# Last stage of a four-stage kernel: the feed-forward norm turned to tokens on partitions, and a fixed place for TensorE's instruction blocks

## Chip, cores and metric

The kernel runs on one core of one Trainium2 chip. The metric is the device time of one launch, in microseconds; the time before is the median of three runs.

## What is computed

The program is a chain of four attention-like and feed-forward stages. The change touches only the last one, a small transformer with its own six layers over 16 sequences of 256 tokens and 128 features (in the kernel: `NSEQ, SEQ = 16, 256`). Cut to what matters:

```python
DEPTH, HEADS, DIM_HEAD, WINDOW = 6, 16, 64, 32
def attn_layer(x, Wqkv, qs, ksc, Wo):
    q, k, v = split(x @ Wqkv, 3)            # 128 -> 3 x 1024
    q = l2norm(q) * qs; k = l2norm(k) * ksc
    q, k = rotated(q), rotated(k)
    return local_attention(q, k, v) @ Wo    # windows of 32, keys of two windows
def ffn_layer(x, g, bln, W1, b1, W2, b2):
    mu = x.mean(-1, keepdims=True)
    var = ((x - mu) ** 2).mean(-1, keepdims=True)
    xn = (x - mu) / jnp.sqrt(var + 1e-05) * g + bln
    ...                                     # gated GELU, 128 -> 2 x 341 -> 128
for i in range(DEPTH):
    x = attn_layer(shift_tokens(x), ...) + x
    x = ffn_layer(shift_tokens(x), ...) + x
```

## The kernel before

The last stage is the method `L3f`. A turn `u` is one sequence in one layer, so there are N = 96 turns; `for i in range(-4, N // 2 + 3)` writes one pair of turns at a time, 48 pairs with real work. For each engine a function (`pe`, `act`, `dve`, `pool`, and `sp` for the DMA queue) holds a list of calls written out by hand: the order of the calls in the list is the order of the instructions on that engine, for turns at different steps (the list for pair i mixes turns 2i-1 to 2i+5). Between engines only semaphores order the work. The state `Z` lies with features on partitions and tokens along the free axis.

A turn on TensorE (`pe`): `project` (line 2626) makes queries, keys and values, 12 matmuls of 512 columns; VectorE and ScalarE scale queries and keys to unit length (`squared` 2835, `sums` 3019, `length` 2843 and 2845, `norm` 3036), GpSimd rotates them (lines 3219, 3228, 3236); `turn_qk` (2639) transposes them, `scores` (2655) makes two calls of 64 small matmuls, VectorE and ScalarE do the softmax, `turn_p` (2668) transposes it, `values` (2682) multiplies by the values in two calls of 32, and `project_out` (2694) goes back to 128 features; `residual` (3088) adds that to `Z`. Every second turn the feed-forward part of a pair follows: `ffn_gate` (2720), `ffn_up` (2727), `ffn_out` (2736). An fp32 matmul that is no transpose leaves two records in the trace, a transpose one.

Between `residual` and the feed-forward part stands the norm that the change rewrites. Before, it keeps features on partitions and takes sums over partitions by matmul: `centre` (2701) multiplies `Z` by `cmat` (identity minus 1/128), `centred` (ACT, 2903) squares the result, `variance` (2707) multiplies the squares by `mean` (all 1/128), `root` (ACT, 2911 and 2913) makes Ln and Exp over 128x256 elements, `normal` (DVE, 3095) multiplies, `affine` (ACT, 2924) applies gain and bias and writes `fn`, the input of the feed-forward part. `turn_p` of the next turn waits for `normal`, since both use the same PSUM bank:

```python
elif u:
    p.wait_ge(*fn_n.at(u - 1))
```

A wait stands either in an instruction or, where an instruction has more than one, as an instruction of its own in the engine's stream. `load_wo` fetches the next layer's output weights once the last turn of a layer has used the old ones.

## Time and profile before

| what | us |
|---|---|
| median of 3 runs | 4657.62 |
| lowest and highest of them | 4648.66, 4662.08 |
| span of the profiled execution | 4655.4 |
| TensorE busy in it | 4360.4 |
| VectorE busy | 3703.2 |
| GpSimd busy | 3648.6 |
| ScalarE busy | 3238.4 |

The span runs from the first to the last instruction of the profiled execution; a time of its own beside the span is not given for it, and the median of the unprofiled runs lies 2.2 us above the span. PE is TensorE's matmul row, PEld its weight loads, DVE VectorE, ACT ScalarE, POOL GpSimd, SP the engine that issues DMAs. "Idle before" an instruction names the engine and line that released it; "issue" means that the profile shows nothing it waited for. The ends of matmuls are modelled, so a busy duration overlaps the next matmul by some 0.16 us and the distance between two starts is the real price. The last stage's first `scores` starts at 1487.0 us of the span and the last at 4593.7.

### The profile page before, as it was taken

The page shows a single profiled execution, that of the slowest core. Times are in us where ns is not written, and L with a number is a line of the kernel's source. Part 1 is how long each engine was busy: PE and PEld are TensorE (multiplying, and loading weights), DVE is VectorE, ACT ScalarE, POOL GpSimd, SP SyncE. Part 2 cuts the span into 40 slices and gives each one's busy share as a digit, 9 for nine tenths or more (in the row PEclk, how much of TensorE's full clock was granted, in tenths as well). Part 3 has the DMA queues.
Part 4 walks back from the last instruction along what each step waited for, and adds up shares of the span by engine and source line. Part 5 has one row for each costly group of instructions (what it writes and reads, how often), then busy time and mean ns, then how long its engine had stood idle before and what let it go on. Part 6 is the DMA issues. An engine that isn't in the chain of part 4 may idle for free.

```text
span 4655.4 us, 137933 instructions
## 1 busy us (share of the span) xinstructions
PE 4360.4 (94%) x56640; PEld 2936.9 (63%) x56640; DVE 3703.2 (80%) x5128; ACT 3238.4 (70%) x6002; POOL 3648.6 (78%) x1951
## 2 busy tenths in 40 slices
PE   7889899978887999999999999999999999999998
PEld 4556688854443666666666666666666666666665
DVE  6874476759997888888888788888888788878885
ACT  4666655657774777777777777777777777777775
POOL 2223344469997999988999899989999898989993
PEclk9999999989998999999999999999999999999999
DMA  2000000023331222322233322323223222322222
GB/s 81 2 2 2 2 1 1 1 110 146 146 146 57 67 63 61 80 65 66 58 70 74 71 63 61 79 66 69 58 67 76 69 64 60 78 68 66 59 68 53
DMA packets 164376, 290.47 MB, mean 62 GB/s; under 512 B 44063, under 2 KB 61350, under 8 KB 159654
## 3 DMA queue, kind: packets, MB, share of 16 engines
q1 hardware_dynamic: 162310, 281.40, 23.2%
q8 instruction: 452, 7.41, 0.7%
q14 instruction: 174, 1.43, 0.1%
q10 hardware_dynamic: 1440, 0.24, 0.0%
HBM read 90.16 MB, written 2.62 MB: 20 GB/s over the span
## 4 chain that ended last, share of the span: by engine, by line
PE 57%; issue 4%; DVE 4%; DMA 2%; ACT 1%; SPq 1%; POOL 0%; DVEq 0%; ACTq 0%
PE ps L2626 19%; PE ps L2682 7%; PE ps L2639 7%; PE ps L2694 7%; PE ps L2655 5%; PE ps L2668 3%; PE ps L2720 3%; PE ps L2736 3%; PE ps L2727 3%; DMA L3f_vw<-L3f_v 2%; DVE L3f_ss L3019 1%; PE ps L2701 1%; PE ps L2707 1%; DVE L3f_raw L3036 1%; SPq L2472 1%
## 5 line engine op out<-in xcount | busy, mean ns | idle before, releaser
L3219 POOL TENSOR_TENSOR L3f_t<-L3f_raw,L3f_rot 128x1024 f32<-128x1024 f32 x384 | 1085.3, 2826 | 246.4 <-DVE L3f_raw L3036 242.8
L2626 PE MATMUL ps<-L3f_wqkv,all_z 128*128 128x512 f32 x2304 | 1154.1, 607 | 11.2 <-DVE L3f_raw L3036 8.8
L3236 POOL TENSOR_TENSOR L3f_raw<-L3f_raw,L3f_t 128x1024 f32<-128x1024 f32 x384 | 911.9, 2375 | 7.5
L3228 POOL TENSOR_TENSOR L3f_raw<-L3f_raw,L3f_rot 128x1024 f32<-128x1024 f32 x384 | 909.0, 2367 | 7.5
L2835 ACT ACTIVATE L3f_sqr<-ps 128x512 f32<-128x512 f32 x768 | 453.1, 595 | 295.8 <-PE ps L2626 292.4
L3036 DVE TENSOR_TENSOR L3f_raw<-ps,L3f_ri 128x512 f32<-128x512 f32 x768 | 498.7, 686 | 163.5 <-ACT L3f_ri L2845 154.4
L3019 DVE TENSOR_REDUCE L3f_ss<-L3f_sqr 128x8 f32<-128x512 f32 x768 | 515.6, 679 | 115.6 <-ACT L3f_sqr L2835 112.3
L2639 PEld LDWEIGHTS ps<-all_ident,L3f_raw 128*128 128x128 f32 x3072 | 363.3, 141 | 307.8 <-issue 270.3
L2626 PEld LDWEIGHTS ps<-L3f_wqkv,all_z 128*128 128x128 f32 x2304 | 395.8, 192 | 234.8 <-issue 180.2
L2639 PE MATMUL ps<-all_ident,L3f_raw 128*128 128x128 f32 x3072 | 474.5, 277 | 9.4 <-POOL L3f_raw L3236 3.7
L2682 PEld LDWEIGHTS ps<-L3f_pT,L3f_vw 128*64 128x64 f32 x12288 | 375.3, 138 | 97.0 <-issue 78.6
L2682 PE MATMUL ps<-L3f_pT,L3f_vw 128*64 128x64 f32 x12288 | 401.8, 224 | 6.5 <-ACT L3f_pT L2886 6.5
L2886 ACT ACTIVATE L3f_pT<-ps 64x1024 f32<-64x1024 f32 x384 | 388.9, 1013 | 13.6 <-PE ps L2668 7.6
L2694 PE MATMUL ps<-L3f_oT,L3f_wo 128*128 128x256 f32 x1536 | 356.2, 386 | 20.4 <-DMA L3f_wo<-in_L_ffn_Wo 17.6
L3080 DVE TENSOR_TENSOR L3f_sm<-L3f_sm,L3f_sl 128x1024 f32<-128x1024 f32 x192 | 349.8, 1822 | 0.1
L2694 PEld LDWEIGHTS ps<-L3f_oT,L3f_wo 128*128 128x128 f32 x1536 | 293.4, 194 | 82.1 <-issue 32.1
L2869 ACT ACTIVATE L3f_kT<-ps 128x512 f32<-128x512 f32 x384 | 228.2, 594 | 165.1 <-PE ps L2639 159.9
L2655 PE MATMUL ps<-L3f_kT,L3f_qT 64*32 64x64 f32 x24576 | 301.0, 226 | 33.0 <-issue 32.8
L2655 PEld LDWEIGHTS ps<-L3f_kT,L3f_qT 64*32 64x32 f32 x24576 | 264.6, 105 | 98.3 <-issue 80.9
L2895 ACT ACTIVATE L3f_oT<-ps 128x1024 f32<-128x1024 f32 x192 | 196.9, 1025 | 185.4 <-PE ps L2682 185.4
L2346 POOL TENSOR_TENSOR L3a_db_x<-L3a_dx,L3a_Bs 128x1024 f32<-128x1024 f32 x128 | 300.2, 2369 | 1.6 <-DMA L3a_Bs<-L3a_rows 1.4
L3046 DVE TENSOR_TENSOR ps<-ps,L3f_lmaskb 128x1024 f32<-128x1024 f32 x192 | 235.5, 1226 | 69.2 <-PE ps L2655 67.9
(332 smaller groups left out, 8632.4 us busy)
## 6 DMA issues: line engine op xcount, KB each, us to landing
L3f_vw<-L3f_v SPq DMA_DIRECT2D x1344, 128.0 KB, 2.4
L3a_Bs<-L3a_rows SPq DMA_DIRECT2D x16, 2048.0 KB, 7.1
L3a_Cs<-L3a_rows SPq DMA_DIRECT2D x16, 2048.0 KB, 11.7
L3f_vw<-L3f_v SPq DMA_DIRECT2D x192, 64.0 KB
L3f_wqkv<-in_L_ffn_Wqkv SPq DMA_DIRECT2D x24, 256.0 KB, 4.3
L3f_wqkv<-in_L_ffn_Wqkv SPq DMA_DIRECT2D x6, 512.0 KB, 4.2
L3f_wo<-in_L_ffn_Wo SPq DMA_DIRECT2D x48, 64.0 KB, 2.4
out<-all_x SPq DMA_DIRECT2D x8, 256.0 KB, 3.2
```

The source lines that it names most:

```text
L2626: p.matmul(PS[:, j % 3, :], Z[:, u % NSEQ, t * P:t * P + P], w, start=True, stop=True).then_inc(proj.sem)
L2639: mm = p.transpose(PS[:, 3, c * P:c * P + P], raw[:, t, (4 * g + c) * P:(4 * g + c + 1) * P], ident[:, :])
L2655: mm = p.matmul(PS[w * WIN:(w + 1) * WIN, 6 + h, a * KEYS:(a + 1) * KEYS], qT[r, t, a, w * WIN:(w + 1) * WIN], kT[r, a, t * P + w * WIN:t ...
L2682: mm = p.matmul(PS[to, 4 + c // 2, (c % 2) * 2 * P + w * HD:(c % 2) * 2 * P + (w + 1) * HD], vw[:, u % 2, t * NW + w, a * HD:(a + 1) * HD] ...
L2694: mm = p.matmul(PS[:, 4, 0:SEQ], wo[:, c, h, :], oT[:, :, c, :, h, :], start=(c + h == 0), stop=(c + h == PAIRS // 2))
L2835: a.activation(sqr[:, i % 2, :], PS[:, j % 3, :], ACT.Square).then_inc(sqr_in.sem)
L2886: op = a.activation(pT[r, t, :, :, h, :].rearrange("p a w q -> p (a w) q"), PS[r, 4:6, :].rearrange("p b (n q) -> p (b n) q", q=WIN), ACT. ...
L3019: v.tensor_reduce(ss[:, 0, i * UH:(i + 1) * UH], heads(sqr[:, i % 2, :]), AX.X, ALU.add).then_inc(ss_in.sem)
L3036: v.tensor_tensor(heads(raw[:, t, g * UNIT:(g + 1) * UNIT]), heads(PS[:, RING.index(x) % 3, :]), ri[:, i * UH:(i + 1) * UH].unsqueeze(2).b ...
L3219: g.tensor_tensor(t.rearrange("p h (b e) -> p h b e", b=2), r.rearrange("p h (b e) -> p h b e", b=2)[:, :, ::-1, :], w[:, 1, :].rearrange( ...
L3228: g.tensor_tensor(r, r, w[:, 0, :].unsqueeze(1).broadcast_to((P, H, HD)), ALU.mult).then_inc(cosined.sem)
L3236: g.tensor_tensor(r, r, t, ALU.add).then_inc(rotated.sem)
```

## The change

The norm is done with tokens on partitions. `turn_z` transposes the 128x256 piece of `Z` into two 128x128 blocks in PSUM (tokens on partitions), `stats` and `moments` (DVE) take mean and variance per token by the batch-norm instructions, `root` makes Ln and Exp on 128x2 elements only, `normal` subtracts the mean and multiplies by the root in two `tensor_scalar` instructions of 128x128, `turn_n` transposes the result back, and `affine` reads PSUM and writes `fn`. `turn_p` of the next turn now waits for `affine` (`fn_in`) and not for `normal`. `cmat`, `mean` and their set-up go.

All four call lists are laid out anew. The pair is now cut at another place (the list starts with what was the tail of the one before), and some calls change places with their neighbours.

```diff
@@ (signals)
-            "got_c:16", "got_m:16", "zeroed", "made:4", ...
+            "got_c:16", "got_m:16", "zeroed", "made:2", ...
+        FETCHED, BEGIN = 256, 140
@@ turn_p
-                    p.wait_ge(*fn_n.at(u - 1))
+                    p.wait_ge(*fn_in.at(u - 1))
@@ pe
-            def centre(u):
-                p.wait_ge(*z_attn.at(u))
-                p.matmul(PS[:, 4, SEQ:2 * SEQ], cmat[:, :], Z[:, u % NSEQ, 0:SEQ], start=True, stop=True).then_inc(c_mm.sem)
-            def variance(u):
-                p.wait_ge(*c_sq.at(u))
-                p.matmul(PS[:, 5, 0:SEQ], mean[:, :], xq[:, :], start=True, stop=True).then_inc(v_mm.sem)
+            def aligned(u):
+                p.addr_align(FETCHED, offset=BEGIN)
+            def turn_z(u):
+                p.wait_ge(*z_attn.at(u))
+                for t in range(TILES):
+                    mm = p.transpose(PS[:, 4, SEQ + t * P:SEQ + (t + 1) * P], Z[:, u % NSEQ, t * P:(t + 1) * P], ident[:, :])
+                mm.then_inc(y_turned.sem)
+            def turn_n(u):
+                p.wait_ge(*y_n.all(u))
+                for t in range(TILES):
+                    mm = p.transpose(PS[:, 4, SEQ + t * P:SEQ + (t + 1) * P], zn[:, t, :], ident[:, :])
+                mm.then_inc(n_turned.sem)
@@ act
-            def centred(u):
-                a.activation(xq[:, :], PS[:, 4, SEQ:2 * SEQ], ACT.Square).then_inc(c_sq.sem)
             def root(u):
-                a.activation(rs[:, :], PS[:, 5, 0:SEQ], ACT.Ln, bias=self.eps[:, :]).then_inc(v_ln.sem)
-                a.activation(rs[:, :], rs[:, :], ACT.Exp, scale=-0.5).then_inc(v_rs.sem)
+                a.activation(zls[:, :], zmv[:, :, 1], ACT.Ln, bias=self.eps[:, :]).then_inc(y_ln.sem)
+                a.activation(zrs[:, :], zls[:, :], ACT.Exp, scale=-0.5).then_inc(y_rs.sem)
             def affine(u):
-                a.activation(fn[:, ...], rs[:, :], ACT.Identity, bias=gb[:, y, 1:2], scale=gb[:, y, 0:1]).then_inc(fn_in.sem)
+                a.activation(fn[:, ...], PS[:, 4, SEQ:2 * SEQ], ACT.Identity, bias=gb[:, y, 1:2], scale=gb[:, y, 0:1]).then_inc(fn_in.sem)
@@ dve
+            def stats(u):
+                v.wait_ge(*y_turned.at(u))
+                for t in range(TILES):
+                    v.bn_stats(zst[:, t, :], PS[:, 4, SEQ + t * P:SEQ + (t + 1) * P]).then_inc(y_st.sem)
+            def moments(u):
+                for t in range(TILES):
+                    v.wait_ge(*y_st.at(u, t))
+                    v.bn_aggr(zmv[:, t, :], zst[:, t, :]).then_inc(y_mv.sem)
             def normal(u):
-                v.tensor_tensor(rs[:, :], PS[:, 4, SEQ:2 * SEQ], rs[:, :], ALU.mult).then_inc(fn_n.sem)
+                for t in range(TILES):
+                    v.tensor_scalar(zn[:, t, :], PS[:, 4, SEQ + t * P:SEQ + (t + 1) * P], zmv[:, t, 0:1], zrs[:, t:t + 1], ALU.subtract, ALU.mult).then_inc(y_n.sem)
@@ the call list of pe, where the pair now starts
+            ffn_gate(2 * i - 1, 1)
+            project_out(2 * i)
+            ffn_up(2 * i - 1, 0)
+            aligned(2 * i)
+            project(2 * i + 2, "v1b")
```

**TensorE behind the first feed-forward matmuls of a pair.** L2720 and L2729 are `ffn_gate` before and after, L2727 and L2736 `ffn_up` (L2736 of the kernel before is `ffn_out`), L2694 `project_out`, L2701 `centre`, L2707 of the changed kernel `turn_z`, "ISA" the alignment directive. Before:

```order
L2720 MATMUL ps<-L3f_fn,L3f_w 128x512 x2
L2694 MATMUL ps<-L3f_oT,L3f_wo 128x256 x8
L2626 MATMUL ps<-L3f_wqkv,all_z 128x512
L2720 MATMUL ps<-L3f_fn,L3f_w 85x512
L2626 MATMUL ps<-L3f_wqkv,all_z 128x512
L2727 MATMUL ps<-L3f_fn,L3f_w 128x512 x2
L2727 MATMUL ps<-L3f_fn,L3f_w 85x512
L2701 MATMUL ps<-all_z,L3f_cmat 128x256
L2626 MATMUL ps<-L3f_wqkv,all_z 128x512
L2639 MATMUL ps<-all_ident,L3f_raw 128x128 x4
L2707 MATMUL ps<-L3f_xq,L3f_mean 128x256
```

The changed kernel:

```order
L2729 MATMUL ps<-L3f_fn,L3f_w 128x512 x2
L2694 MATMUL ps<-L3f_oT,L3f_wo 128x256 x8
L2736 MATMUL ps<-L3f_fn,L3f_w 128x512
L2700 ISA
L2626 MATMUL ps<-L3f_wqkv,all_z 128x512
L2729 MATMUL ps<-L3f_fn,L3f_w 85x512
L2626 MATMUL ps<-L3f_wqkv,all_z 128x512
L2707 MATMUL ps<-all_ident,all_z 128x128 x2
L2736 MATMUL ps<-L3f_fn,L3f_w 128x512
L2736 MATMUL ps<-L3f_fn,L3f_w 85x512
L2626 MATMUL ps<-L3f_wqkv,all_z 128x512 x2
```

One `ffn_up` now stands ahead of the directive, and the transposes of `Z` come ahead of the other two.

**TensorE in the odd turn of a pair, from `project_out` on.** Before:

```order
L2694 MATMUL ps<-L3f_oT,L3f_wo 128x256 x8
L2639 MATMUL ps<-all_ident,L3f_raw 128x128 x4
L2626 MATMUL ps<-L3f_wqkv,all_z 128x512
L2701 MATMUL ps<-all_z,L3f_cmat 128x256
L2639 MATMUL ps<-all_ident,L3f_raw 128x128 x4
L2626 MATMUL ps<-L3f_wqkv,all_z 128x512
L2707 MATMUL ps<-L3f_xq,L3f_mean 128x256
L2626 MATMUL ps<-L3f_wqkv,all_z 128x512
L2655 MATMUL ps<-L3f_kT,L3f_qT 32x64 x64
L2639 MATMUL ps<-all_ident,L3f_raw 128x128 x4
L2668 MATMUL ps<-all_ident,L3f_sm 128x128 x8
```

The changed kernel (L2707 is `turn_z`, L2715 `turn_n`):

```order
L2694 MATMUL ps<-L3f_oT,L3f_wo 128x256 x8
L2639 MATMUL ps<-all_ident,L3f_raw 128x128 x4
L2626 MATMUL ps<-L3f_wqkv,all_z 128x512
L2707 MATMUL ps<-all_ident,all_z 128x128 x2
L2639 MATMUL ps<-all_ident,L3f_raw 128x128 x4
L2626 MATMUL ps<-L3f_wqkv,all_z 128x512
L2655 MATMUL ps<-L3f_kT,L3f_qT 32x64 x64
L2715 MATMUL ps<-all_ident,L3f_zn 128x128 x2
L2639 MATMUL ps<-all_ident,L3f_raw 128x128 x4
L2626 MATMUL ps<-L3f_wqkv,all_z 128x512
L2668 MATMUL ps<-all_ident,L3f_sm 128x128 x8
```

The second step of the norm stands behind the `scores` call, where before it stood one transpose group and one projection behind the first.

**VectorE in that odd turn of the changed kernel.** L3088 is `residual`, L3098 `stats`, L3108 `moments`, L3118 `normal`, L3073 the softmax's reciprocal, L3019 `sums`:

```order
L3088 TENSOR_TENSOR all_z<-all_z,ps 64x256 x2
L3098 BN_STATS L3f_zst<-ps 128x6 x2
L3073 RECIPROCAL L3f_sl<-L3f_sl 128x16
L3108 BN_AGGR L3f_zmv<-L3f_zst 128x2 x2
L3019 TENSOR_REDUCE L3f_ss<-L3f_sqr 128x8
L3118 TENSOR_SCALAR L3f_zn<-ps,L3f_zmv,L3f_zrs 128x128 x2
```

These six instructions of three calls take the place of one `normal` of 128x256, which stood five rows behind `residual`.

## Rows read from the trace of the kernel before

**Rows 1.** The page: span and busy time of each engine (share, instructions).
```profile
span 4655.4 us, 137933 instructions
PE 4360.4 (94%) x56640; PEld 2936.9 (63%) x56640; DVE 3703.2 (80%) x5128; ACT 3238.4 (70%) x6002; POOL 3648.6 (78%) x1951
```
**Rows 2.** Busy time by stretch: three pairs of turns, PE, PEld, DVE, ACT, POOL, granted clock.
```profile
2608.30:2672.10 63.80, 63.80 (x998) 43.15 (x996) 54.35 (x79) 48.74 (x87) 58.43 (x24) 1.00 0.29 69
2672.10:2735.90 63.80, 63.31 (x978) 42.65 (x976) 54.63 (x78) 48.18 (x85) 59.86 (x25) 1.00 0.29 65
2735.90:2801.10 65.20, 63.25 (x966) 42.32 (x964) 54.28 (x78) 47.90 (x85) 61.15 (x25) 1.00 0.30 67
```
**Rows 3.** Instructions that write or read at line 2655: durations, first and last start.
```profile
L2655 PE MATMUL ps<-L3f_kT,L3f_qT x24576: 212/216/311, 1487.0 to 4593.7; 64*32 64x64 f32 x200
```
**Rows 4.** Chain of waits, 2500 to 2580 us: start, length, piece.
```profile
2520.00 0.43 PE ps L2701 x2
...
2521.29 0.44 PE ps L2639 x4
2521.73 0.43 PE ps L2707 x2
2522.16 0.86 PE ps L2626 x2
```
**Rows 5.** Waits of PE in the last stage: us in total, times, longest.
```profile
PE ps L2655 <- issue: 32.8, 24, 2.3
PE ps L2694 <- DMA L3f_wo<-in_L_ffn_Wo: 17.6, 5, 4.2
PE ps L2701 <- DVE all_z L3088: 12.8, 8, 2.5
PE ps L2668 <- DVE L3f_rs L3095: 10.6, 25, 0.5
```
**Rows 6.** PE in order of time around three `scores` calls: start, length, idle before.
```profile
2792.30 1.38 PE L2655 MATMUL ps<-L3f_kT,L3f_qT 64*32 64x64 f32 x107
2795.17 0.42 PE L2655 MATMUL ps<-L3f_kT,L3f_qT 64*32 64x64 f32 x21 [1.48 <-issue]
...
2805.82 1.48 PE L2655 MATMUL ps<-L3f_kT,L3f_qT 64*32 64x64 f32 x128
2807.24 0.55 PE L2639 MATMUL ps<-all_ident,L3f_raw 128*128 128x128 f32 x3
...
3444.41 1.47 PE L2655 MATMUL ps<-L3f_kT,L3f_qT 64*32 64x64 f32 x114
3447.62 0.34 PE L2655 MATMUL ps<-L3f_kT,L3f_qT 64*32 64x64 f32 x14 [1.74 <-issue]
3447.89 1.55 PE L2626 MATMUL ps<-L3f_wqkv,all_z 128*128 128x512 f32 x3
```
**Rows 7.** The page's DMA queues: the one that carries instructions, packets and MB.
```profile
q8 instruction: 452, 7.41, 0.7%
```
**Rows 8.** Groups by line and form, DVE and ACT: busy, mean ns.
```profile
L1091 DVE BATCH_NORM_STATS2 L_ln_st<-all_x 128x6 f32<-128x128 f32 x32 | 9.3, 294 | 1.0
L591 DVE BATCH_NORM_AGGREGATE L_ln_mv<-L_ln_st 128x2 f32<-128x6 f32 x32 | 5.5, 175 | 3.4 <-POOL L_xn L694 3.4
L201 DVE TENSOR_SCALAR L_qz_p<-L_kf,L_rsc 128x128 f32<-128x128 f32 x1 | 0.3, 282 | 0.0
L3095 DVE TENSOR_TENSOR L3f_rs<-ps,L3f_rs 128x256 f32<-128x256 f32 x96 | 39.9, 415 | 5.8 <-ACT L3f_rs L2913 5.7
L3073 DVE RECIPROCAL L3f_sl<-L3f_sl 128x16 f32<-128x16 f32 x192 | 46.6, 243 | 0.1
L3019 DVE TENSOR_REDUCE L3f_ss<-L3f_sqr 128x8 f32<-128x512 f32 x768 | 515.6, 679 | 115.6 <-ACT L3f_sqr L2835 112.3
L977 ACT ACTIVATE L_ln_ls<-L_ln_mv,all_eps 128x2 f32<-128x2 f32 x16 | 4.7, 294 | 4.4 <-DVE L_ln_mv L1100 4.3
L985 ACT ACTIVATE L_ln_rs<-L_ln_ls 128x2 f32<-128x2 f32 x16 | 3.3, 204 | 0.0
L504 ACT ACTIVATE L_yb<-ps,L_ssc 128x256 bf16<-128x256 f32 x16 | 7.6, 474 | 6.5 <-PE ps L321 6.5
```
**Rows 9.** Chain of waits again: the piece that stands ahead of the alignment.
```profile
2511.40 3.45 PE ps L2694 x16
```

## Prediction before the run

> **What bounds the kernel now.** I read the page first: TensorE is busy 4360.4 of 4655.4 us, ahead of all others [rows 1]. Then the busy time by stretch, with the stretch set to one pair of turns. Two neighbouring pairs take 63.80 us each, with TensorE busy for all but half a microsecond, at a granted clock of 1.00 (the 2.4 GHz level), while VectorE stands at 54.4, ScalarE at 48.2 and GpSimd at 59.9 [rows 2]. So in a clean pair TensorE's own work sets the pace, GpSimd has about 4 us of room and VectorE 9. The first and last `scores` of the stage start at 1487.0 and 4593.7 us [rows 3]; that is 3106.7 us, and the last call stands some 47.7 pairs behind the first, so the mean pair takes 65.1 us. Against 63.8 that leaves 1.3 us a pair, about 62 us, in which TensorE stands.
>
> The waits of PE say where [rows 5]: 32.8 us inside `scores`, put down to "issue", that is to nothing that another engine did; 17.6 us for the output weights at five layer ends; 12.8 us in front of `centre`; 10.6 us in front of `turn_p`. The timeline shows what the first kind is [rows 6]. A clean call of 128 records takes 1.42 us from its start to the next line (2805.82 to 2807.24). Another stops after 107 records and goes on 1.48 us later, a third stops after 114. Neither has a semaphore inside: only the first matmul of a call waits. The page shows that TensorE's instructions come by DMA: 452 packets with 7.41 MB [rows 7], 16,394 bytes each. TensorE has 56,640 loads and as many matmuls [rows 1] and some 2,400 waits as instructions of their own, 115,700 in all, so a packet holds 256. A clean call uses up 256 instructions, one whole block, in 1.42 us, at a pace that nothing else in the pair reaches. Counted from the program, a pair has 970 records of each kind and 29 waits, 1969 instructions, which is seven blocks and 177; so the places where a block ends move on by 79 instructions in each pair, and only in some pairs they fall where a whole block is used up at that pace. I read the stops as TensorE waiting for its next block. The first of the two calls began 256 - 2 x 107 = 42 places behind the start of a block, the other 28.
>
> **The change, part by part.**
>
> *TensorE's norm work.* `centre` and `variance` cost 0.43 us each, their places in the chain; a group of four transposes costs 0.44, so one costs 0.11 [rows 4]. Removed: 0.86 us a turn. Added: four transposes, 0.44. That is 0.42 us a turn, times 96 turns: **-40 us**. All of it lies on the path, since in a clean pair nothing else limits. As checks, 63.8 - 0.84 = 62.96 us a pair is still above GpSimd's 59.9.
>
> *The stops inside `scores`.* 24 of them with 32.8 us of idle time [rows 5]. Idle time is counted from the modelled end of the matmul before, 0.216 us long [rows 3], while its neighbour would have started at once; that adds 24 x 0.22 = 5 us, so they cost 38. With the pair fixed to eight blocks, every pair has the same places. I count them from the program: the four `scores` calls begin 25, 202, 177 and 136 places behind the start of a block. The last three are far from 28 and 42. The first is not, and that is the open point. But ahead of it now stand three projections, 2.58 us at 0.86 each [rows 4], where one stood before; the block starts ahead of them, so it has over 3 us more or less free of haste before the call begins. I take **-38** for the stops and **+5** for a remainder in that call. The bounds of the remainder are 0 and the full stop in every pair (rival 3).
>
> *The padding.* 79 empty instructions in nearly every pair, 3990 in all by my count of the program. No row shows one. From below they cost nothing: they stand behind `project_out`, which keeps the array busy for 3.45 us [rows 9], and behind an `ffn_up` of 0.86, if the sequencer runs ahead meanwhile. From above I price them at the fastest rows of the trace, 1.42 us for 256 instructions in `scores`: 5.5 ns each, 0.44 us a pair, 21 us. I take **0**, by the row of `project_out`, which is eight times longer than that. The Trainium skill ("Runtime: NRT & Kernel Launch", section on instruction fetch mechanics) names a floor of about 20 cycles an instruction for an engine's sequencer, and the Trainium skill ("Advanced Engine Details and Errata", Clock Domains) runs TensorE's at 1.2 GHz: an estimate of 63 us were nothing hidden, with which the sum would be 4654. The `scores` rows here, at 5.5 ns an instruction, are faster than that floor.
>
> *VectorE.* Added per turn: two statistics at 294 ns, two aggregates at 175, two `tensor_scalar` at 282, less one multiplication at 415: +1.09 us, +2.2 a pair, to 56.8 of 63 [rows 2, 8]. ScalarE loses Square, Ln, Exp and Identity over 256 columns and gains Ln at 294, Exp at 204 and an Identity out of PSUM at 474 [rows 8]: it gets shorter, and no longer works on the way from the first step to the second but for 0.5 us. Neither is the bound. What counts is the way in the odd turn: from `turn_z` to `turn_n` lie statistics (0.59), a reciprocal (0.24), aggregates (0.35), then a sum (0.68) beside the two ScalarE steps, and `normal` (0.56): 2.42 us and some hand-overs. TensorE covers it with a transpose group, a projection and a `scores` call, 0.44 + 0.86 + 1.42 = 2.72 [rows 4, 6]. That is tight. If it is late, `turn_n` stands, and behind it the transposes of keys, a projection and `turn_p`. In the even turn over 8 us lie between them. `turn_p` now waits for `affine`, two steps further on than `normal`; it already lost 10.6 us to that wait before. I take 0.15 us a pair, **+7**; the bounds are -23 (both norm waits of rows 5 go) and +38 (0.8 us a pair, one hand-over of every engine late).
>
> *The rest.* The wait for the output weights stays, since `project_out` keeps its place behind `ffn_gate`. The set-up of `cmat` and `mean` was hidden. The lists laid out anew issue the same projections, transposes and rotations, and the DMA queue's list is not touched.
>
> Sum: 4655.4 - 40 - 38 + 5 + 0 + 7 = 4589 for an execution like the profiled one; the median lies 2.2 us higher: **4591 us**.
>
> **Rivals.**
>
> 1. *A wait takes the place of what is saved.* The norm in the odd turn comes late, or the padding is not covered. For it speaks the 0.3 us of slack above; against it that VectorE still idles 6 us a pair. At 0.3 to 0.8 us a pair (14 to 38 us) instead of 0.15 the time is 4598 to 4635.
>
> 2. *The stops are something else*, and stay wherever blocks lie. Then only the norm's 40 us come off, and up to 21 us of padding are added: 4617 to 4640. For it speaks only that no row names a cause. Against it: the stops fall deeper in the call as the place drifts. The 1.48 and 1.74 us in [rows 6] come where a block would end, which speaks against it too. The Trainium skill ("Runtime: NRT & Kernel Launch", instruction fetch mechanics) holds that fetching is hidden because issue is slower than the refill, and crossing a block "mostly hidden", which is this rival; those two rows disagree with it if they are what I take them for.
>
> 3. *The fixed place is a bad one.* The first `scores` call begins 25 places behind a block's start, just where the calls of [rows 6] at 28 and 42 stopped. If three projections ahead of it don't help, the stop comes in each pair and not in one of two. The third call of [rows 6] took 3.48 us (3444.41 to 3447.89) where a clean one took 1.42: 2.06 us, times 47 pairs, is 97 us. 4657.6 - 40 - 38 + 97 - 0 = 4677, or with the 7 us of waits 4684: slower. It decides from 1.6 us a pair on (78 / 48), where the gain is eaten.
>
> **How the numbers follow.** Forecast 0.60, with a range of its own from 4570 to 4605; better than that, if the norm's waits go, 0.08, to 4558; rival 1 0.14; rival 2 0.06; rival 3 0.12. The range from 4558 to 4650 leaves out rival 3 and the ends of the others. A measurement of this kernel can tell some 0.3%, 14 us, from no change: faster means below 4644. Faster: the forecast, what is better, and nearly all of rivals 1 and 2, 0.82, with a half-grown rival 3 taken off. Same, a rival 3 with half its price or rival 1 at twice its price: 0.07. Slower: 0.11.
>
> **What would show it.** In the profile after, the transposes of `turn_z` and `turn_n` should be 0.11 us from start to start. `scores <- issue` should fall from 32.8 us to under 8, and all four calls take 1.4 to 1.5 us in every pair; 2 us or more in the first call of each pair would be rival 3, stops at changing places rival 2. A clean pair should take 63.0 us. The instruction queue should carry 16 or so packets more (3990 / 256). PE's waits for `normal` and for `affine` should stay below 20 us in sum; if `turn_n` or `turn_p` stands for 0.5 us in each pair, it is rival 1. Were the clean pair still 63.8, my reading of what bounds the pair would be wrong.

## The result, and the profile after

The changed kernel takes 4936.7 us (median of 4 runs, 4934.8 to 4943.8) against 4659.9 for the kernel before on the same chip: 1.0603 times as long, 95% interval 1.0586 to 1.062. The forecast was 4591 us with a range to 4650, so it is wrong in sign and by 346 us.

The page of the kernel after, to be held against [rows 1] and [rows 7]:

```profile
span 4933.5 us, 142496 instructions
PE 4405.5 (89%) x56640; PEld 2920.1 (59%) x56640; DVE 3716.1 (75%) x5607; ACT 3175.9 (64%) x5906; POOL 3609.9 (73%) x1950
q8 instruction: 467, 7.65, 0.7%
```

The queue carries 15 packets more, as counted. TensorE issues as many matmuls as before, in 45 us *more* busy time though its norm work shrank, and it stands still 528 us where it stood 295. The waits of PE, to be held against [rows 5]: line waited at, releaser, us in all, times, longest.

```profile
PE ps L2626 <- issue: 210.7, 47, 13.4
PE ps L2655 <- issue: 57.8, 38, 2.1
PE ps L2626 <- DVE L3f_raw L3036: 13.4, 8, 4.2
PE ps L2694 <- DMA L3f_wo<-in_L_ffn_Wo: 12.9, 5, 3.3
...
PE ps L2715 <- DVE L3f_zn L3118: 2.6, 2, 2.2
```

The first row is new, and has nothing another engine did behind it: `project` stands 47 times, once a pair. The second has grown from 24 to 38 stops. The wait for the new norm (`turn_n`, L2715) came twice in the stage. Where the first row comes from shows in the timeline of PE behind `project_out`, in the pair that ends at 2629 us (start, length, tile, records, idle before):

```profile
2612.55 3.62 PE L2694 MATMUL ps<-L3f_oT,L3f_wo 128*128 128x256 f32 x16
2616.00 1.02 PE L2736 MATMUL ps<-L3f_fn,L3f_w 128*128 128x512 f32 x2
2621.29 1.10 PE L2626 MATMUL ps<-L3f_wqkv,all_z 128*128 128x512 f32 x2 [4.26 <-issue]
2622.22 1.87 PE L2729 MATMUL ps<-L3f_fn,L3f_w 128*85 128x512 f32 x2
2623.88 1.91 PE L2626 MATMUL ps<-L3f_wqkv,all_z 128*128 128x512 f32 x2
```

and in that of the weight loads:

```profile
2613.85 1.92 PEld L2694 LDWEIGHTS ps<-L3f_oT,L3f_wo 128*128 128x128 f32 x9
2615.80 0.39 PEld L2736 LDWEIGHTS ps<-L3f_fn,L3f_w 128*128 128x128 f32 x2
2621.26 0.30 PEld L2626 LDWEIGHTS ps<-L3f_wqkv,all_z 128*128 128x128 f32 x2 [5.06 <-issue]
```

The third view is ScalarE's, with the gelu for which this `ffn_up` waits: its first weight load carries the semaphore wait `g_in`.

```profile
2615.07 0.69 ACT L2937 ACTIVATE L3f_gg<-ps,L3f_b 128x512 f32<-128x512 f32 x1
```

The gelu ends at 2615.76. The weight load and the first empty instruction both start at 2615.80, when `project_out` is all but done.

Between the last weight load of `ffn_up` and the first of `project` stand the padding's empty instructions and nothing else. The two `ffn_up` records need 0.86 us, so the array should have gone on at 2616.86; it went on at 2621.29, 4.43 us later. The sequencer, the part of TensorE that takes the instructions in order, had been held by the wait for the gelu and had no more than four places ahead of the array when the padding began. Then a second thing is seen: the two records of `ffn_gate` (L2729) take 1.87 us from an engine that does them in 1.02. The busy time by stretch says why (stretch, its length, busy time and instructions of PE, PEld, DVE, ACT, POOL; the granted clock; DMA share, GB/s):

```profile
2560.88:2629.29 68.41, 64.14 (x972) 42.28 (x971) 53.56 (x88) 47.00 (x84) 59.02 (x24) 0.98 0.34 82
2616.86:2621.29 4.43, 0.17 (x2) 0.04 (x1) 2.68 (x4) 0.00 (x0) 3.35 (x2) 1.00 0.00 0
2621.29:2625.59 4.30, 4.30 (x7) 1.53 (x8) 0.00 (x0) 2.04 (x3) 4.30 (x2) 0.61 0.26 59
```

The first row is one pair, against [rows 2]: 68.41 us instead of 63.80. The second is the dry stretch: PE has the end of one matmul in it, ScalarE and the DMA engines nothing. The third is what follows: the granted clock is at its lower level, 1.2 GHz, for most of 4.30 us. Between 1600 and 4593 us of the span the trace has 38 stretches at the lower level, 222 us in all, where the kernel before has 9 with 31 us.

In this pair the first `scores` call was clean. In the next one it was not:

```profile
2640.18 1.37 PE L2655 MATMUL ps<-L3f_kT,L3f_qT 64*32 64x64 f32 x115
2643.02 0.34 PE L2655 MATMUL ps<-L3f_kT,L3f_qT 64*32 64x64 f32 x13 [1.47 <-issue]
```

It begins 25 places behind a block's start and stops after 115 records: 25 + 2 x 115 = 255, the end of the block. That is rival 3, and it holds beside the padding. Of the other three calls only two stop in the whole run, once each, behind their last record. The time at which the next block comes can be read too. The trace has each packet of the instruction queue with its start and length; here one starts at 2640.21, just as the call begins, and lands at 2641.42, and the array goes on at 2643.02. In all 38 pairs that stop, the stop ends 2.24 to 2.99 us after the start of the last packet and 1.21 to 1.61 us after its landing. So it is the arrival of the next block that ends a stop, with a delay that varies little; the prediction had inferred this from places alone.

### The profile page after: what moved, and what is told of

It reads as the page before. It is cut to its first block and busy times, and to the rows that moved or that the text cites. A ratio compares the mean times of both kernels' runs of the same rounds, so it can differ in the third digit from the quotient of the medians.

```text
span 4933.5 us, 142496 instructions
## 1 busy us (share of the span) xinstructions
PE 4405.5 (89%) x56640; PEld 2920.1 (59%) x56640; DVE 3716.1 (75%) x5607; ACT 3175.9 (64%) x5906; POOL 3609.9 (73%) x1950
## 5 line engine op out<-in xcount | busy, mean ns | idle before, releaser
L3246 POOL TENSOR_TENSOR L3f_t<-L3f_raw,L3f_rot 128x1024 f32<-128x1024 f32 x384 | 1026.3, 2673 | 538.7 <-DVE L3f_raw L3036 537.3
L2626 PE MATMUL ps<-L3f_wqkv,all_z 128*128 128x512 f32 x2304 | 1211.4, 633 | 226.1 <-issue 210.7
L3019 DVE TENSOR_REDUCE L3f_ss<-L3f_sqr 128x8 f32<-128x512 f32 x768 | 513.7, 674 | 135.8 <-ACT L3f_sqr L2845 132.5
L2865 ACT ACTIVATE L3f_v<-ps 128x512 f32<-128x512 f32 x384 | 227.8, 593 | 389.5 <-PE ps L2626 388.8
L2694 PE MATMUL ps<-L3f_oT,L3f_wo 128*128 128x256 f32 x1536 | 348.0, 380 | 15.7 <-DMA L3f_wo<-in_L_ffn_Wo 12.9
L2655 PE MATMUL ps<-L3f_kT,L3f_qT 64*32 64x64 f32 x24576 | 300.6, 225 | 57.8 <-issue 57.8
L2694 PEld LDWEIGHTS ps<-L3f_oT,L3f_wo 128*128 128x128 f32 x1536 | 287.6, 190 | 75.0 <-issue 30.3
L3098 DVE BATCH_NORM_STATS2 L3f_zst<-ps 128x6 f32<-128x128 f32 x192 | 47.5, 289 | 362.6 <-PE ps L2707 362.6
L2875 ACT ACTIVATE L3f_qT<-ps 128x512 f32<-128x512 f32 x384 | 227.4, 592 | 124.4 <-PE ps L2639 123.1
```

The lines of the kernel that those rows point to most:

```text
L2626: p.matmul(PS[:, j % 3, :], Z[:, u % NSEQ, t * P:t * P + P], w, start=True, stop=True).then_inc(proj.sem)
L2655: mm = p.matmul(PS[w * WIN:(w + 1) * WIN, 6 + h, a * KEYS:(a + 1) * KEYS], qT[r, t, a, w * WIN:(w + 1) * WIN], kT[r, a, t * P + w * WIN:t ...
L2694: mm = p.matmul(PS[:, 4, 0:SEQ], wo[:, c, h, :], oT[:, :, c, :, h, :], start=(c + h == 0), stop=(c + h == PAIRS // 2))
L3019: v.tensor_reduce(ss[:, 0, i * UH:(i + 1) * UH], heads(sqr[:, i % 2, :]), AX.X, ALU.add).then_inc(ss_in.sem)
L3246: g.tensor_tensor(t.rearrange("p h (b e) -> p h b e", b=2), r.rearrange("p h (b e) -> p h b e", b=2)[:, :, ::-1, :], w[:, 1, :].rearrange( ...
```

## The experiments

They are told by subject, not in the order in which they ran; each ratio is against runs of the kernel before on the same chip. In the expectations "theory A" is the padding: each empty instruction costs time of the sequencer, which is hardly ahead of the array; "theory B" is that the new lists or the norm make TensorE late. What later ones call only "theory" they state themselves; mostly it is that a `scores` call stops where it begins a little behind the start of a block of 256. The rivals stand with each.

**1. Without the directive.** The change with `aligned(2 * i)` taken out of the list.

```diff
-            aligned(2 * i)
```

> The changed kernel without the alignment directive; norm and call lists as changed. Theory A (padding): each empty instruction holds TensorE's sequencer for 71 ns, the array runs dry for 5.1 us a pair (246 us in all) and the granted clock falls behind it (some 60 us more); both go, and the stops for instruction blocks fall from 65 us to about the 38 of the kernel before, so 4937 - 246 - 60 - 27 = about 4605 us, clock back at 0.98, PE waits for 'issue' ahead of L2626 gone. Theory B (the new lists or the norm on tokens make TensorE late): little changes, 4880 or more.

Measured: 4617.0 us, ratio 0.9898 (0.9881 to 0.9915). All of the loss is the directive's, 320 us of it, and norm and lists alone gain 45. Stops inside `scores` stay: 48.1 us in 38 of them, at changing records of the call. Counted through the stream, all but two still stand at a block's end.

**2. The same places, without executed padding.** The directive can cross the gap by a branch instead.

```diff
-                p.addr_align(FETCHED, offset=BEGIN)
+                p.addr_align(FETCHED, offset=BEGIN, max_nops=0)
```

> The changed kernel with the same directive, but the padding is branched over (at most one executed), so the places of the blocks stay as they are. Theory A (padding): 4937 - 246 - 60 = about 4630 us, with the first scores call of most pairs still stopping for 1.7 us (some 65 us, as in the changed kernel), so about 25 us above the kernel without the directive. Rival (a branch costs a refill of the instruction block): 2 to 4 us a pair more, 4730 to 4820. Theory B: 4880 or more.

Measured: 4625.2 us, ratio 0.991 (0.988 to 0.9941), 312 us below the change. `project <- issue` is gone; its packets are still 467. Here is the sum of what the padding did, between two kernels that differ in nothing else but the branch. The page of this one:

```profile
span 4618.7 us, 138554 instructions
PE 4315.1 (93%) x56640; PEld 2894.0 (63%) x56640; DVE 3734.3 (81%) x5607; ACT 3177.2 (69%) x5906; POOL 3654.5 (79%) x1950
```

The spans differ by 314.8 us. TensorE's idle time differs by 224.4 of them (528.0 against 303.6), of which 210.7 stand in front of `project` and 7.4 inside `scores`. The other 4405.5 - 4315.1 = 90.4 us are the same matmuls taking longer. Most of that is the price of the clock: matched matmul by matmul from start to start, 85 us of the loss lie in stretches at the lower level. And the fixed place of the change, 25, is no gain that these runs can show: with it the kernel is 8 us slower than with no fixed place (experiment 1), which is less than the scatter of its four runs (4603.9 to 4633.0).

**3. A smaller block, less padding.** `FETCHED, BEGIN = 64, 12` in place of `256, 140`; the page counts 139,296 instructions, 790 more than without the directive, against 3990.

> The changed kernel with the directive set to multiples of 64 places (64, offset 12) instead of 256: about 15 executed empty instructions a pair instead of 79, and the places drift again. Theory A: 15 x 71 ns = 1.07 us a pair, less the 0.65 us that the sequencer runs ahead, so 0.4 us x 48 = 20 us above the kernel without the directive and no fall of the clock: about 4625 us. If the cost were one of aligning itself and not of the number of empty instructions, it would stay near 4900.

Measured: 4659.2 us, ratio 0.9985 (0.9972 to 0.9998), a miss by 34 us. It is 42 us above experiment 1, but not by the padding itself. In the trace empty instructions start 71 ns apart (median) in all kernels that execute them, so 15 of them take 1.07 us, and the array has 1.06 us of work left when the first one starts. Behind `ffn_up` the array stands 5 us in all, 2 of them in the first pair. The waits say where the rest went; the first two rows are this kernel's, the last two experiment 1's:

```profile
PE ps L2655 <- issue: 57.8, 47, 2.3
PE ps L2626 <- DVE L3f_raw L3036: 41.9, 29, 4.2
...
PE ps L2655 <- issue: 48.1, 38, 2.3
PE ps L2626 <- DVE L3f_raw L3035: 13.7, 12, 4.2
```

A projection waits for VectorE's `norm` 28 us more, the one behind `turn_n` above all. One such stop:

```profile
2721.55 4.68 POOL L3263 TENSOR_TENSOR L3f_raw<-L3f_raw,L3f_t 128x1024 f32<-128x1024 f32 x2
2723.86 3.44 DVE L3080 TENSOR_TENSOR L3f_sm<-L3f_sm,L3f_sl 128x1024 f32<-128x1024 f32 x1
2727.23 0.68 DVE L3036 TENSOR_TENSOR L3f_raw<-ps,L3f_ri 128x512 f32<-128x512 f32 x1
2727.96 1.12 PE L2626 MATMUL ps<-L3f_wqkv,all_z 128*128 128x512 f32 x2 [1.50 <-DVE L3f_raw L3036]
```

VectorE's `scale` (L3080) takes 1.22 us where GpSimd stands; here it takes 3.44 beside GpSimd's rotation, and `norm` comes late. Of the 30 stops of over 0.2 us in which a projection waits for `norm`, 22 come right behind a `scale` of over 2.5 us; in experiment 1 none of 12. Why the two engines meet so more often with this padding was not tried. The stops inside `scores` add 10 us. So this run prices 15 empty instructions behind `ffn_up` at next to nothing, and its miss is a shift of the other engines that I hadn't foreseen.

**4. The directive in the kernel before.** Nothing else changed; it stands right behind `project_out`, ahead of `project(2i+4, "v1b")`.

```diff
             project_out(2 * i + 2)
+            if 0 <= 2 * i + 2 < N:
+                p.addr_align(256, offset=140)
             project(2 * i + 4, "v1b")
```

> The kernel before, old norm and old lists, with the directive (256, offset 140) put ahead of project(2i+4, v1b), behind project_out. Theory A: 5 us of dry array a pair and the lower clock behind it come here too, 4660 + 246 + 60 = 4966, less or more by what the fixed place does to the stops (-38 to +60): 4930 to 5020. Theory B: the lists or the norm were the cost, so this stays within 40 us of 4660.

Measured: 4795.7 us, ratio 1.0289 (1.0262 to 1.0316); slower, but by half of what I expected. `project <- issue` is 84.6 us in 46 pairs, 1.84 each with one of 13.5 and a median of 1.6, and not 4.5. The fixed place costs something too: by the stops in the trace the first `scores` call of a pair now begins 8 places behind a block's start, `scores <- issue` is 72.6 us in 47 stops for 32.8 in 24, and the array stops after record 124 in nearly all: 8 + 2 x 124 = 256. In the trace the first empty instruction issues as `project_out` begins, so its 3.45 us [rows 9] do cover padding. When I wrote the next expectation I took that for a rule, that the sequencer leads by some 38 places and not by a time. The traces say otherwise. The last wait ahead of the padding is here `project_out`'s own, for ScalarE's `spread` (L2897), and in 41 of 47 pairs the first empty instruction starts 0.12 to 0.18 us after `spread` ends. In the change it is `ffn_up`'s, for the gelu, and in 46 of 47 pairs it starts 0.05 us after the gelu ends. With a lead of 38 places it would have started as `project_out` begins in the change too, since `project_out` and `ffn_up` have only 36. The largest lead at which an empty instruction begins in these traces is 34 places.

**5. The padding moved ahead in the change.** One line up, and `BEGIN` less by the four places of `ffn_up`, so that all that follows keeps its place.

```diff
-        FETCHED, BEGIN = 256, 140
+        FETCHED, BEGIN = 256, 136
             project_out(2 * i)
-            ffn_up(2 * i - 1, 0)
             aligned(2 * i)
+            ffn_up(2 * i - 1, 0)
```

> The change with its 79 executed empty instructions a pair, put ahead of the ffn_up behind project_out instead of behind that ffn_up; BEGIN is 136 for 140, so that all that follows keeps its places. Theory (an empty instruction takes 71 ns of TensorE's sequencer, which is only some 38 places ahead of the array; behind project_out, whose places hold 0.1 us or more of array work each, the 3.4 us of project_out cover part of the 5.7 us; an ffn_up in between drains that): the array is dry some 2.0-2.4 us a pair instead of 5.1, the granted clock no longer falls behind it, and the time is 4625 + 48 x 2.2 = 4715-4745. Rival (the padding costs the array its full length wherever it stands): 4900-4940, as in the change itself.

Measured: 4759.2 us, ratio 1.0218 (1.0185 to 1.0251). The direction holds, 177 us less than the change by four instructions moved; the time is 14 us above the expected range. The waits explain it: the last wait ahead of the padding is now `project_out`'s, met when the array has some 4 us of work left, and in the change it was `ffn_up`'s, met with 1.06 us left. PE's waits are from the profiled execution, the slowest of the four (4781.1 us):

```profile
PE ps L2736 <- ACT L3f_gg L2937: 55.5, 36, 1.7
...
PE ps L2736 <- issue: 21.8, 11, 4.8
```

Together 77.3 us in 47 pairs, 1.64 each. Some of it is put down to ScalarE, but the sequencer was busy with empty instructions up to the moment at which `ffn_up` issued: a releaser is the last event the profile knows, not the cause. The clock still falls in some pairs: 82 us at the lower level between 1600 and 4593 us, and PE's busy time is 4366.2, 51 us above experiment 2. So my "no longer falls" was wrong; it falls less often.

The change itself holds a test of this, with the order of instructions unchanged. In the five pairs in which `project_out` has to wait for a new layer's weights, the gelu is done while `project_out` still has most of its work ahead. One of them:

```profile
2685.04 0.69 ACT L2937 ACTIVATE L3f_gg<-ps,L3f_b 128x512 f32<-128x512 f32 x1
...
2685.33 3.69 PE L2694 MATMUL ps<-L3f_oT,L3f_wo 128*128 128x256 f32 x16 [2.64 <-DMA L3f_wo<-in_L_ffn_Wo]
2688.86 1.02 PE L2736 MATMUL ps<-L3f_fn,L3f_w 128*128 128x512 f32 x2
2691.55 0.67 PE L2626 MATMUL ps<-L3f_wqkv,all_z 128*128 128x512 f32 x1 [1.67 <-DVE L3f_raw L3036]
```

The gelu ends at 2685.73, the first empty instruction starts at 2685.78 and the last at 2691.48, just ahead of `project`; so the `norm` that the view names is again a bystander. The array stands 1.8 us here and 1.4 to 2.5 in the other four pairs of a new layer, where it stands 4.8 (median) in the rest.

**6. The fixed place moved.** Experiment 2 with `BEGIN` 176.

```diff
-        FETCHED, BEGIN = 256, 140
+        FETCHED, BEGIN = 256, 176
```

> The change with the gap crossed by a branch instead of executed padding (as in the second experiment), and the fixed place moved by 36: BEGIN 176 in place of 140, so the four scores calls begin 61, 238, 213 and 172 places behind a block's start instead of 25, 202, 177 and 136. Theory (a scores call that begins in the first 40 or so places of a block stops about 1.7 us, others don't): the 50.4 us of 'scores <- issue' in the second experiment fall below 15, and the time from 4625 to 4570-4585. Rival (the first scores call stops because of where it stands in the pair, whatever its place; or any fixed place costs one stop a pair somewhere): 'issue' idle of PE stays at 45 us or more, on this line or another, and the time at 4620-4630.

Measured: 4570.7 us, ratio 0.9805 (0.9789 to 0.9822). `scores <- issue` fell to 14.7 us in 8 stops; 54 us below experiment 2 (49 by the two ratios, the runs being on different chips) for moving 36 places.

**7. A place that should be bad for two other calls.** The same with `BEGIN` 220.

> As the kernel with BEGIN 176, but BEGIN 220: the four scores calls begin 105, 26, 1 and 216 places behind a block's start, so two calls a pair (the second and the third) lie in the band in which calls of the kernel before stopped, and the first does not. Theory (the place decides): one to two stops a pair, in the calls that now lie in the band, 'scores <- issue' 60-110 us, 4630-4700, slower than BEGIN 176 by 60 us or more. Rival (only the first call of the pair can stop, for what runs ahead of it): no stop anywhere, as fast as BEGIN 176 within 0.3%.

Measured: 4644.8 us, ratio 0.997 (0.9956 to 0.9985), 74 us above experiment 6. `scores <- issue` is 80.5 us in 84 stops. In the trace all 47 second calls stop, after record 115 in 41 and 114 in five; 40 of 47 third calls, after 126 to 128; no first call. They begin at 26 and 1: 26 + 2 x 115 = 256, 1 + 2 x 127 = 255. One second call:

```profile
2672.94 1.37 PE L2655 MATMUL ps<-L3f_kT,L3f_qT 64*32 64x64 f32 x114
2675.40 0.34 PE L2655 MATMUL ps<-L3f_kT,L3f_qT 64*32 64x64 f32 x14 [1.09 <-issue]
```

So a place can make any of these calls stop or leave it clean, and it is always the block's end at which TensorE stands. But how wide the bad stretch is depends on the call. Counted through the records (to a place or two), in experiment 1, where the places drift, 18 of 19 second calls that began 0 to 98 places behind a start stopped, and third calls only from 5 to 29; in the kernel before none of ten third calls from 2 to 47 did.

**8. A place that keeps all four calls clear.** The same with `BEGIN` 80.

> As the fastest kernel so far (BEGIN 176) with BEGIN 80: the four scores calls begin 221, 142, 117 and 76 places behind a block's start, all four elsewhere than at BEGIN 176, and none within 50 places behind or in front of a start except the first (35 ahead of the next). Theory (only calls that begin in the first 40 or so places of a block, or a few ahead of one, stop): few stops, 4560-4580, the same as BEGIN 176 within 0.3%. Rival (BEGIN 176 happens to be good for another reason, any other place costs stops): 'scores <- issue' above 40 us and 4610-4630.

Measured: 4554.9 us, ratio 0.9773 (0.9758 to 0.9788): the fastest of all. The time is 5 us better than the expected range. The first two calls never stop, the third and the fourth once each, at their last record. One pair of it, from the same transpose group as in the change:

```profile
2557.32:2619.90 62.58, 62.40 (x971) 41.92 (x970) 53.72 (x88) 47.00 (x84) 59.91 (x25) 1.00 0.32 74
```

**9. The padding kept, the place mended.** The change with `BEGIN` 176, padding executed.

> The change as it is, padding executed, with BEGIN 176 in place of 140. Theory (padding and place add up: the padding costs what the change lost against the kernel with the branch, 4937 - 4625 = 312 us, the place what BEGIN 176 gained there, 54 us): 4883, between 4865 and 4900, 'project <- issue' still above 200 us, 'scores <- issue' below 20. Rival (behind the dry stretch and at the lower clock the place matters less or more): 4920-4940, or below 4850.

Measured: 4910.7 us, ratio 1.0535 (1.0518 to 1.0551). The place gains 26 us here, not 54, and the time is 11 us above the expected range:

```profile
PE ps L2626 <- issue: 200.6, 50, 6.5
PE ps L2655 <- issue: 36.3, 24, 2.3
```

The padding's price stays. It is not quite the same padding: 3770 empty instructions are executed and not 3990, 220 of them saved ahead of the first pair, which is where `project <- issue` lost its 10 us. The call that begins at 61 stops in 24 pairs, where behind a branch it did in 8, after record 97 or 98 in all but one: 61 + 2 x 97 = 255. At place 61 it depends on something else whether the first call stops. What that is was not tried.

**10. The place alone.** The kernel before with its old norm and lists, and a branch in place of experiment 4's padding; `BEGIN` 80, so that its calls begin at 204, 155, 129 and 76.

```diff
+            if 0 <= 2 * i + 2 < N:
+                p.addr_align(256, offset=80, max_nops=0)
             project(2 * i + 4, "v1b")
```

> The kernel before, its norm and its lists untouched, with one fixed place a pair behind project_out and the gap crossed by a branch: BEGIN 80, by which its four scores calls begin 204, 155, 129 and 76 places behind a block's start. Theory (the place alone is worth the stops inside scores, 38 us): 'scores <- issue' from 32.8 to below 12 us, 4615-4630. Rival (a branch a pair, or the block boundary that now falls elsewhere, costs as much as it saves): 4640-4665.

Measured: 4618.4 us against 4665.0, ratio 0.9908 (0.9892 to 0.9925). The stops are gone, for 47 us (35 to 50 by the interval of the ratio); the forecast had 38, which lies within.

**11. The norm alone.** The kernel before, its lists kept, with `turn_z` where `centre` stood, `turn_n` two calls (in the odd turn) or four (in the even) behind where `variance` stood, and the statistics and `affine` as near to them as the lists allow. The layout is mine.

```diff
-            centre(2 * i + 1)
+            turn_z(2 * i + 1)
             turn_qk(2 * i + 3, 1, 0)
             project(2 * i + 4, "k0b")
-            variance(2 * i + 1)
             project(2 * i + 4, "v0a")
             scores(2 * i + 3, 0)
+            turn_n(2 * i + 1)
```

> The kernel before with the new norm alone: its own call lists, with centre and variance replaced by turn_z and turn_n, no fixed place, no padding. Theory (the norm's 40 us lie on the path; the stops inside scores stay as they were, at changing places): 4615-4625, 'scores <- issue' 28-45 us, transposes 0.11 us apart. Rival (the new norm brings waits of its own in these lists): 4635-4660, with 15 us or more of PE idle on turn_n or turn_p. If the lists laid out anew are worth nothing by themselves, this equals the first experiment (4617) within 0.3%.

Measured: 4741.3 us, ratio 1.0177 (1.0161 to 1.0192): a miss by 120 us, and the rival did not reach so far either. PE's waits:

```profile
PE ps L2668 <- ACT L3f_fn L2925: 50.0, 93, 1.3
PE ps L2655 <- issue: 43.2, 33, 2.5
PE ps L2715 <- DVE L3f_zn L3117: 28.6, 36, 2.8
...
PE ps L2639 <- ACT L3f_qT L2874: 18.6, 49, 1.3
```

`turn_p` (L2668) waits for `affine` in nearly every turn, `turn_n` for `normal` in 36, and the transposes behind them for their copies. The new norm's steps stand later in these lists, and what follows them waits.

**12. The lists alone.** Experiment 6 with the old norm put back: `centre` in `turn_z`'s place, `variance` behind `project(2i+3, "q0b")` in the even turn and ahead of `scores(2i+3, 0)` in the odd one, `centred` ahead of `root`. Again my layout.

> The fastest kernel so far (lists of the change, gap crossed by a branch, BEGIN 176, median 4571) with the old norm put back: centre and variance in place of turn_z and turn_n, centred, root, normal and affine as before; the scores calls keep their places (61, 238, 217, 172). Theory (centre and variance take 0.86 us of TensorE a turn, the four transposes 0.44, and all of the difference lies on the path): 4571 + 96 x 0.42 = 4611, between 4600 and 4622, TensorE's busy time up by 40. Rival (the new lists give other room too, so that the norm's part is smaller): 4571-4595. Rival (the old norm doesn't fit these lists: ScalarE's Square and the second matmul come late): above 4630, with PE idle on variance.

Measured: 4707.6, 4723.0 and 4736.3 us (a fourth run took 24,151 us and is left out), ratio 1.0146 (1.0123 to 1.0169); by the spans of the profiled runs, 4706.3 and 4561.2, it is 145 us above experiment 6. Its first row of waits:

```profile
PE ps L2627 <- DVE L3f_raw L3043: 63.0, 55, 4.2
```

A projection waits for VectorE's `norm` once a pair, in lists that made it wait 10.2 us in 11 stops with the new norm. In 41 of the 55 stops the `norm` stands right behind a `scale` of over 2.5 us, as in experiment 3 (77 of 192 take so long here, 9 in experiment 6). So this run can't give the norm's own price. What it shows, with experiment 11, is that norm and lists belong together: the norm alone, laid out as I did, costs 86 us, the lists alone 58 even with a good place, and both together gain 45.

## Why the prediction was wrong

**TensorE's norm work: right, but not by itself.** The two transposes of `turn_z` take 0.22 us from start to start, 0.11 each, as priced; those of `turn_n` 0.27. Norm and lists gain 45 us (experiment 1); the forecast had 40 - 7 = 33. But "the lists laid out anew issue the same projections, transposes and rotations", which priced them at nothing, is wrong: with the old lists the same norm loses 86 us (experiment 11). Nor did the 63.0 us of a clean pair hold: in experiment 8 it is 62.58 and less, so the lists gave more than room for the norm.

**The stops inside `scores`: right reading, wrong remainder.** That TensorE waits for its next block stands, by the packets in the trace, and a place behind the block's start moves the stops: experiments 6, 7, 8 and 10 do it. Their price was 47 us in the kernel before for 38 forecast. The step that failed here is the +5 for the call at place 25, "ahead of it now stand three projections". They don't help. The call stopped in 38 pairs, `scores <- issue` rose from 32.8 to 57.8 us, and where the place came for nothing (experiment 2) it gained nothing. That is rival 3, which got a chance of 0.12. It was priced as if it stopped in all 47 pairs, 97 us; by the starts in the trace the 38 calls lost 67 us, where the forecast had 5. This alone would have left the time inside the range: experiment 2 is 4625.2 us.

**The padding: the step that decides.** "I take 0", with an upper bound of 5.5 ns each, 21 us, and the condition "if the sequencer runs ahead meanwhile". Measured: 312 us. Two things were wrong. The bound came from the fastest rows of the trace, `scores`, and an empty instruction was taken to be no slower than a matmul; it takes 71 ns, thirteen times as long, 5.7 us a pair from the first to the last. And the condition failed. `project_out`'s 3.45 us and `ffn_up`'s 0.86 were counted as cover, as if the sequencer had run ahead by both. But the `ffn_up` ahead of the directive waits for ScalarE's gelu, which the prediction doesn't mention. In 46 of 47 pairs the first empty instruction starts 0.05 us after the gelu ends; in 41 of them the array then has 1.06 us of work left, and the padding takes 5.8 from its first instruction to the next weight load, so 4.8 lie bare (median, by the starts; the profile counts idle time from the modelled end of the matmul before and gives 0.16 less). The estimate of 63 us, worked out from the floor of 20 cycles an instruction that the Trainium skill ("Runtime: NRT & Kernel Launch", instruction fetch mechanics) states, was the only sign of a price, and I set it aside because `scores` goes faster. The trace agrees with it only as a floor for empty instructions: they take 71 ns, four times what the estimate had for them, while `scores` goes below it.

**The clock: not in the forecast at all.** Behind 4 to 5 us in which the array stands, the granted clock is at 1.2 GHz for a few us in most pairs, and that is 85 to 90 of the 312 us. Experiment 4's gap, 1.6 us by the starts (median), left the clock nearly as it was (38 us at the lower level between 1600 and 4593 us, 31 in the kernel before, 44 in experiment 2); experiment 5's, 1.8 us, brought 82 us. What makes the difference between these two was not tried.

**New waits of the norm: right.** `turn_n` waited 2.6 us, and `turn_p` for `affine` 1.1 us, in sum below the 7 allowed, in the change and as much in experiments 1 and 2; the way through the odd turn, called tight, was not. (Two bounds of the recorded text don't follow from its own terms: rival 1 at 0.8 us a pair gives 4622 and not 4635, and both norm waits gone give 4561 and not 4558. Neither matters for the result.)

**The sum, with what was measured:** 4660 - 45 for norm and lists + 8 for the place + 312 for the padding = 4935, against 4936.7. It closes because its terms are the differences between the kernels of experiments 1 and 2 and the change; the 8 is within the scatter.

## What to carry to other kernels

Before instructions that do nothing are put into a dense engine's stream, find their own price on that engine, and look for the last call ahead of them that waits for another engine. The sequencer can't run ahead past a wait that is not met, so what covers the padding is the array work that is left when that wait ends. Here 79 empty instructions cost the sequencer 5.8 us; behind an `ffn_up` that waits for a late gelu 4.8 us of that lay bare, and moving four instructions took 177 us of the loss away.

The aim itself was sound. Keep stretches that use up a block of 256 instructions in 1.4 us from beginning just behind a block's start, cross the gap by a branch, and check all such stretches at once, since each offset moves all four. That gives 4554.9 us, 2.3% less than the kernel before. How far behind a start is safe differs from call to call, so the stops have to be counted in the trace and not only worked out. And try a new chain of steps and the order around it as one thing: either alone was slower here.

## What the runs showed of the hardware

An empty instruction of TensorE's starts 71 ns after the one before it (median), while `scores` goes through an instruction every 5.5 ns [rows 6]. It starts only once the last semaphore wait ahead of it is met: 0.05 us after the gelu's end in 46 of 47 pairs of the change, with four places or fewer ahead of the array in 41 of them. A branch per pair over up to 79 places costs nothing that these runs can tell (experiment 10 gains no less than the stops were priced at).

A dense `scores` call stops at the end of a block of 256 instructions when the next block isn't there: in the change the stops end 2.24 to 2.99 us after the start of the last instruction packet and 1.21 to 1.61 us after its landing, and the call reaches the block's end 1.19 us (median) after its own start. Calls that began up to 43 places behind a start mostly stopped, but never the third call in the kernel before; the second call in experiment 1 stopped up to place 98. In experiments 8 and 10, with places from 76 to 221, none did but for three at the last record of a call.

After a dry stretch of 4.4 us the array worked at 1.2 GHz for several us, with the same instructions taking 1.87 us for 1.02. VectorE's `scale` of 128x1024 takes 1.22 us while GpSimd stands and took 3.44 beside GpSimd's rotation (experiment 3).
